# A graph network's attention layer: destination rows stored unscaled, their factor moved into the edge weights and the last root

### What does this kernel compute?

```python
def _layernorm(x, axis=-1, eps=1e-05):
    m = jnp.mean(x, axis=axis, keepdims=True)
    v = jnp.var(x, axis=axis, keepdims=True)
    return (x - m) / jnp.sqrt(v + eps)

def _L3_gnn_ref(feat, W, src, dst):
    ft = (feat @ W.T).reshape(N, H, D)          # H = 4, D = 32
    ft_src = ft[src]
    ft_dst = ft[dst]
    a = jnp.einsum('ehd,ehd->eh', ft_src, ft_dst) / jnp.sqrt(jnp.float32(D))
    m = jax.ops.segment_max(a, dst, num_segments=N)
    e = jnp.exp(a - m[dst])
    denom = jax.ops.segment_sum(e, dst, num_segments=N)
    sa = e / denom[dst]
    rst = jax.ops.segment_sum(ft_src * sa[:, :, None], dst, num_segments=N)
    return (rst + feat.reshape(N, -1, D)).reshape(N, H * D)
...
x = _layernorm(x + _L2_gnn_ref(x, L2_gnn_W, L2_gnn_b, src, dst), axis=-1)
x = _layernorm(x + _L3_gnn_ref(x, L3_gnn_W, src, dst), axis=-1)
```

### Which lines change?

The destination rows are stored after the bias and before any scaling, so the scaling of each quad on VectorE, its root on ScalarE and its reciprocal are gone. All roots and reciprocals of both ends are taken at once behind the loop. The factor of a destination row goes into `weight` (through `joined`, source reciprocal times destination root), and the final layer norm, which now works on rows that are too large by that root, gets an eps for each edge, `eps_last`, added to the sum of squares by one more small VectorE operation in each window. The gathers now wait for the store, and for the turn and the square of the quad that was in the slot.

```diff
@@ convolutions, sync @@
             for t in range(QUADS):
-                sp.wait_ge(dst_ready, t + 1)
+                sp.wait_ge(biased, QUADS + t + 1)
                 sp.dma_start(dst_rows[t, :, :], flat(far[t % RING])).then_inc(dst_stored[t % RING], 16)
@@ convolutions, gpsimd, destination gathers @@
                 if e % CW == 0:
                     wait(pool, dst_stored[(q - QUADS) % RING], 16 * ((q - QUADS) // RING))
+                if e % CW == 0 and q >= QUADS + RING:
+                    pool.wait_ge(turned, q - RING + 1)
+                    pool.wait_ge(end_sq, q - RING + 1)
@@ convolutions, scalar @@
-            def dst_root(t):
-                e = t * CW
-                act.wait_ge(end_total_ready, QUADS + t + 1)
-                nc.scalar.activation(end_total[:, 1, e:e + CW], end_total[:, 1, e:e + CW], ACT.Sqrt,
-                                     bias=g["eps_col"][:, 0:1], scale=1.0 / D).then_inc(dst_std_ready, 1)
-
             for q in range(2 * QUADS):
                 end_square(q)
-                if q > QUADS:
-                    dst_root(q - QUADS - 1)
...
-            dst_root(QUADS - 1)
-            nc.scalar.activation(end_total[:, 0, :], end_total[:, 0, :], ACT.Sqrt, bias=g["eps_col"][:, 0:1],
+            act.wait_ge(end_total_ready, 2 * QUADS)
+            nc.scalar.activation(end_total[:, :, :], end_total[:, :, :], ACT.Sqrt, bias=g["eps_col"][:, 0:1],
                                  scale=1.0 / D).then_inc(end_std_ready, 1)
@@ convolutions, vector @@
-            def dst_scale(t):
-                e = t * CW
-                dve.wait_ge(dst_std_ready, t + 1)
-                nc.vector.reciprocal(end_rstd[:, 1, e:e + CW], end_total[:, 1, e:e + CW]).then_inc(dst_rstd_ready, 1)
-                dve.wait_ge(dst_rstd_ready, t + 1)
-                dve.wait_ge(turned, QUADS + t + 1)
-                nc.vector.tensor_tensor(quad(QUADS + t), quad(QUADS + t),
-                                        end_rstd[:, 1, e:e + CW].unsqueeze(2).to_broadcast([P, CW, D]), ALU.mult
-                                        ).then_inc(dst_ready, 1)
-
...
                 if q > QUADS:
-                    dst_scale(q - QUADS - 1)
                     multiply_ends(q - QUADS - 1)
-            dst_scale(QUADS - 1)
             multiply_ends(QUADS - 1)
 
             dve.wait_ge(end_std_ready, 1)
-            ch.mark(nc.vector.reciprocal(end_rstd[:, 0, :], end_total[:, 0, :]))
+            ch.mark(nc.vector.reciprocal(end_rstd[:, :, :], end_total[:, :, :]))
...
+            nc.vector.tensor_tensor(joined[:, :], end_rstd[:, 0, :], end_total[:, 1, :], ALU.mult)
+            nc.vector.scalar_tensor_tensor(out=g["eps_last"][:, :], in0=end_total[:, 1, :], scalar=D * EPS / 4.0,
+                                           in1=end_total[:, 1, :], op0=ALU.mult, op1=ALU.mult)
             dve.wait_ge(lines_psum, 2)
...
-                    end_rstd[:, 0, half::2].unsqueeze(1).to_broadcast([P, HEADS, LINES]), ALU.mult)
+                    joined[:, half::2].unsqueeze(1).to_broadcast([P, HEADS, LINES]), ALU.mult)
@@ attention_sums @@
-                wait(act, total_ready, w - 1)
+                wait(act, raw_ready, w - 1)
...
-                nc.scalar.activation(std[:, window(w)], total[:, window(w)], ACT.Sqrt, bias=g["eps_quarter"][:, 0:1],
-                                     scale=1.0 / D).then_inc(std_ready, 1)
+                nc.scalar.activation(std[:, window(w)], total[:, window(w)], ACT.Sqrt, scale=1.0 / D
+                                     ).then_inc(std_ready, 1)
...
-                nc.vector.tensor_reduce(total[:, window(w)], square[w % 2][:, :, :], AXX, ALU.add
+                nc.vector.tensor_reduce(raw[:, window(w)], square[w % 2][:, :, :], AXX, ALU.add
+                                        ).then_inc(raw_ready, 1)
+                dve.wait_ge(raw_ready, w + 1)
+                nc.vector.tensor_tensor(total[:, window(w)], raw[:, window(w)], g["eps_last"][:, window(w)], ALU.add
                                         ).then_inc(total_ready, 1)
```

More of the change, by code:

```diff
@@ L206, in gnn_kernel @@
         half_centre = sb("half_centre", [P, P])
-        eps_quarter = sb("eps_quarter", [P, 1])
         eps_both = sb("eps_both", [P, 1])
@@ L243, in gnn_kernel @@
             base_pass(nc, locals(), x1n_t, u1_t, l1_rows)
-            with nc.sbuf_tensor("weight", [P, EDGE_COLS, HEADS], FP32) as weight:
+            with (nc.sbuf_tensor("weight", [P, EDGE_COLS, HEADS], FP32) as weight,
+                  nc.sbuf_tensor("eps_last", [P, EDGE_COLS], FP32) as eps_last):
                 convolutions(nc, locals(), l1_rows)
@@ L446, in _ @@
             nc.gpsimd.memset(g["eps_col"][:, :], EPS)
-            nc.gpsimd.memset(g["eps_quarter"][:, :], EPS / 4.0)
             nc.gpsimd.memset(g["eps_both"][:, :], EPS * EPS / 4.0)
@@ L1901, in attention_sums @@
         square = [sc.sb(f"square{s}", [P, CW, D]) for s in two]
-        total, std, rstd = (sc.sb(n, [P, g["EDGE_COLS"]]) for n in ("total", "std", "rstd"))
+        raw, total, std, rstd = (sc.sb(n, [P, g["EDGE_COLS"]]) for n in ("raw", "total", "std", "rstd"))
         base_in = [sc.sem(f"base_in{b}") for b in range(BASES)]
-        sq_ready, total_ready, std_ready, rstd_ready = (
-            sc.sem(n) for n in ("sq_ready", "total_ready", "std_ready", "rstd_ready"))
+        sq_ready, raw_ready, total_ready, std_ready, rstd_ready = (
+            sc.sem(n) for n in ("sq_ready", "raw_ready", "total_ready", "std_ready", "rstd_ready"))
         sums = EdgeSums(nc, g, sc, "s", g["out"], g["half_centre"], 0, rows, room,
@@ L2051, in convolutions @@
                                 "pe_step"))
-        dst_std_ready, dst_rstd_ready, dst_ready = (sc.sem(n) for n in ("dst_std_ready", "dst_rstd_ready", "dst_ready"))
         dst_stored = [sc.sem(f"dst_stored{r}") for r in range(RING)]
```

### What does the profiler show before the change?

How to read it: one execution, slowest core, us unless ns; L and a number is a source line. 1 busy time by engine, 2 the same in 40 slices (tenths; PEclk the granted TensorE clock), 3 DMA queues, 4 the chain that set the end, 5 groups by cost and what they waited for, 6 DMA issues and landing times. The chain is left out here.

```text
span 4407.2 us, 50574 instructions
## 1 busy us (share of the span) xinstructions
PE 2696.4 (61%) x13562; PEld 1956.0 (44%) x13582; DVE 2782.3 (63%) x6234; ACT 1853.9 (42%) x3663; POOL 2840.5 (64%) x2478
## 2 busy tenths in 40 slices
PE   7884789799999994444699960048200035444692
PEld 4454788754444443333698640035100024444461
DVE  4458976433333337888788787789358972455791
ACT  4550000045555557989533146643135653222241
POOL 6734766645555556730477588777888877765376
PEclk9997898999999995555799985579655566555796
DMA  9994458733333327989899689964479951222251
GB/s 337 394 385 69 70 129 234 215 150 134 138 139 134 134 110 293 349 324 346 311 399 393 148 219 356 357 240 115 67 195 313 369 177 53 74 91 84 91 178 61
DMA packets 401336, 922.90 MB, mean 209 GB/s; under 512 B 88471, under 2 KB 171818, under 8 KB 401082
## 3 DMA queue, kind: packets, MB, share of 16 engines
q1 hardware_dynamic: 218114, 701.96, 43.2%
q0 software_dynamic: 155232, 164.95, 17.1%
q10 hardware_dynamic: 27736, 53.12, 3.3%
HBM read 547.43 MB, written 374.83 MB: 209 GB/s over the span
## 5 line engine op out<-in xcount | busy, mean ns | idle before, releaser
L1688 PE MATMUL conv_psum<-conv_room,l_rows 128*128 128x256 f32 (+3 forms) x784 | 239.5, 450 | 362.3 <-DVE conv_room L1727 325.2
L768 POOL DMA_INDIRECT h<-l_rows,l_oi x196 | 341.1, 1740 | 183.0 <-DMA h<-l_rows,l_oi 73.1
L1580 POOL DMA_INDIRECT l_rows<-x1n,far_end x196 | 224.8, 1147 | 274.6 <-POOLq L262 215.2
L1672 POOL DMA_INDIRECT u<-l_rows,sort_own x196 | 320.0, 1633 | 93.5 <-issue 56.1
L1232 ACT ACTIVATE mlp_act<-mlp_p_z,t,a 128x512 f32<-128x512 f32 x392 | 283.6, 773 | 229.5 <-PE mlp_p_z L1272 229.5
L1672 POOL DMA_INDIRECT x<-l_rows,sort_own x196 | 339.5, 1732 | 62.8 <-issue 61.3
L1272 PE MATMUL mlp_p_z<-mlp_hT,W1T 128*128 128x512 f32 x784 | 370.4, 595 | 1.6 <-DVE mlp_hT L1184 1.6
L1281 PE MATMUL mlp_p_z<-mlp_act,W2T 128*128 128x512 f32 x784 | 368.8, 593 | 0.0
L1511 PE MATMUL out_p_r<-ident,out_rb 128*128 128x128 f32 x784 | 192.9, 428 | 267.8 <-ACT out_rb L1490 267.8
L1197 DVE BATCH_NORM_STATS2 mlp_stats<-mlp_z 128x512 f32 (+1 forms) x196 | 135.7, 692 | 340.2 <-ACT mlp_z L1243 340.2
L1688 PEld LDWEIGHTS conv_psum<-conv_room,l_rows 128*128 128x128 f32 x784 | 144.8, 195 | 452.9 <-issue 366.5
(11 more groups left out here) (347 smaller groups left out, 7806.9 us busy)
## 6 DMA issues: line engine op xcount, KB each, us to landing
h<-prep_xb ACTq DMA_DIRECT2D x98, 512.0 KB, 7.9
l_arena<-h SPq DMA_DIRECT2D x98, 512.0 KB
mlp_hb<-h SPq DMA_DIRECT2D x98, 512.0 KB, 3.7
z_t<-mlp_z POOLq DMA_DIRECT2D x98, 512.0 KB, 3.0
out_zb<-z_t SPq DMA_DIRECT2D x98, 512.0 KB, 6.5
x1n<-out_y SPq DMA_DIRECT2D x98, 512.0 KB, 5.1
base_qb<-x1n SPq DMA_DIRECT2D x98, 512.0 KB, 7.2
u<-base_ub SPq DMA_DIRECT2D x98, 512.0 KB, 6.0
```

The costliest lines, as they stand in the source:

```text
L768: pool.indirect_dma_start(table, bass.IndirectOffsetOnAxis(ap=oi[:, e:e + 1], axis=0), rows[:, e, :], None, compute_op=ALU.add).then_inc(a ...
L1580: pool.indirect_dma_start(rows[:, e, :], None, table, bass.IndirectOffsetOnAxis(ap=g["far_end"][:, 1, e:e + 1], axis=0)).then_inc(arrived[ ...
L1672: pool.indirect_dma_start(self.table, at, self.rows[:, e, :], None, compute_op=ALU.add).then_inc(self.added[c], 16)
L1688: last = nc.tensor.matmul(self.p_T[s][:, n * P:self.SPAN], rows[:, w * self.CW + n, :], self.same[s][:, self.BLOCK[n]:self.BLOCK[n + 1]], ...
```

### What were the times without the change?

| what | value |
|---|---|
| time, median of 3 | 4414.56 us (4413.15 to 4419.47) |
| the profiled execution's own time | 4408.93 us |
| its span | 4407.2 us |
| busy in the span: PE, DVE, ACT, POOL | 61%, 63%, 42%, 64% |
| destination gathers, first and last start | 3773.3 to 4057.4 us |
| last scope's scatters, first and last start | 4142.8 to 4390.1 us (register move), 4143.6 to 4396.7 us (the issue) |
| from 4145 to 4280 us (135 us): PE, DVE, ACT, POOL busy | 135.00, 123.14, 62.85, 103.51 us |

### Did it help?

The edit saved 1.1% of the run time.

| what | before | after |
|---|---|---|
| time, median of 4 runs each | 4417.02 us | 4371.1 us (4360.53 to 4375.84) |
| ratio | | 0.9893, 95% interval 0.9873 to 0.9914 |
| span of the profiled execution | 4407.2 us | 4358.8 us |

The kernel became 46 us faster, 1.1%. The forecast was 4390 us with a range from 4380 to 4399 us: the direction was right, and the gain was larger than the range held.

A forecast was written before the change was run, and what follows sets the result against it. GpSimd was taken to set the pace of the destination gathers, held by a ring-slot wait. From 4414.6 us, 27 for the wait and 1 behind the last quad come off and 3 of losses are added: 4390 us, range 4380 to 4399.

The forecast's parts named there:

- The wait itself: Destination gathers on GpSimd: the wait for a ring slot vanishes, 86.5 - 59.4 = 27.1 us saved.
- The two added semaphore waits of GpSimd: Destination gathers, two more waits in each quad: 0 to 4 us of the saving given back.
- the length of a gather: Destination gathers, 196 of 1.014 us: each may move by 0.02 us, 4 us either way.
- the stages ahead of the change: Everything before the destination gathers: the forecast sum has no term for it.
- The term for the last scope: Last scope: 0.2 to 0.3 us more VectorE in a window stays below the scatters' pace; 0 to 2 us lost.
- Its case for a slower kernel: Last scope: busier VectorE stretches each scatter by over 0.14 us, 29 us against 28 saved, about 4416 us; slower: 0.01.
- The tail: VectorE behind the last quad: three scalings go, 2.4 us; big reciprocal doubles, 1.37 us more; net 1 us saved.

### Why the gain came, and why it was larger than forecast

**The main cause is the time at which a destination quad is stored, not the work that was removed.** GpSimd gathers destination rows into a ring of four quads and paces that stage. Before, a quad was stored only after its scaling, and VectorE scaled a quad only after it had taken in the second one behind it; the gathers waited for the ring slot. With the store right behind the bias the stage went from 284.1 to 243.4 us. The kernel before with a fifth slot in the ring, and all of the scaling still there, needed 243.6 us for the stage and was 41 us faster than before. The kernel after with the store put late again, and no scaling, needed 278.8 us and kept only 12 us of its gain, all of it in the stages ahead of the gathers. With a late store the removed scaling was worth 5.3 us of the stage (284.1 to 278.8), with an early one or a fifth slot nothing.

**The wait itself was sized right.** The forecast took the idle time between the gathers, 86.5 us, less the plain issue of the source gathers, 59.4 us, and expected 27.1 us. Measured were 26.8 us (86.5 to 59.7). The two added semaphore waits of GpSimd, for which up to 4 us were set aside, cost nothing that shows.

**The step that failed: the length of a gather was taken as nearly fixed, 4 us either way.** It gave another 13.9 us (mean 1014 to 943 ns). A gather that starts while VectorE runs an operation with both inputs in SBUF is held until that ends: in the kernel before, all 68 gathers over 0.96 us ended 0.81 to 0.82 us behind the end of the bias or the scaling. The 39 that had the bias running just after their start took 1.16 us on the mean, the 34 with the scaling 1.10 us; the others took 0.94 us. How many are held does not follow from how much VectorE does but from the phase. The bias of a quad starts about 2.6 us behind the start of that quad's last gather, which is two gathers of 1.25 us and a little. Without the slot wait the second gather of the next quad has therefore just started, mostly 0.05 to 0.25 us before the bias, and is not held. The slot wait, before the first gather of a quad and 0.55 us on the mean (26.8 us over 49 quads), moved the second one into the bias (mean 1125 ns) and the third into the scaling (1059 ns). With a fifth slot the scaling stayed, the wait went, and the mean was 945 ns. Two spare adds on VectorE in each quad of the kernel after, both inputs in SBUF, made 32 of 196 gathers longer than 0.96 us, where there had been none, and the stage 5.8 us longer, at the same idle time. So a part of what a wait costs was booked as busy time, and the forecast, which counted only the idle column, could not see it. The mean was there to be questioned: the shortest and the median gather took 939 and 945 ns, the longest 1445.

The Trainium skill, in "SBUF — State Buffer", section "Who interferes with whom", says that a VectorE instruction with two SBUF inputs contends with a GpSimd instruction that reads SBUF, and one with a single SBUF input outside the two-port modes does not. This case's trace agrees for the destination gathers: 1.162 and 1.099 us under the two operations with both inputs in SBUF, 0.948 us under the product that reads PSUM, 0.944 us under the reductions. The same section also tells of a probe in which a `tensor_tensor` did not stall DMA, and infers why; here the added `tensor_tensor` operations did hold DMAs that GpSimd issued (0.996 us on the mean in place of 0.94), and the measurement decides. That the gather's reading of its row numbers is what is held was not isolated.

**The second step that failed: the stages ahead of the change were taken as untouched.** They ended 13.1 us earlier in the profiled run, the fastest of the four; by the medians their part is about 11 us (45.9 less the 35.3 below). The removed constant, one column, had moved the tiles of those stages by 32 bytes. With that column and its memset put back, unused, the kernel was 36 us faster than before in place of 46, which is what the stages at the change give alone (-40.7 + 0.3 + 5.2 - 0.1 = -35.3 us). In four traces with the new addresses the destination gathers start at 3760 to 3768 us, in three with the old ones at 3773 to 3779 us, and the base pass, which moves about 400 GB/s throughout, takes 275 to 279 us against 283 to 285. An unused column added to the kernel before, which moves the tiles 32 bytes the other way, brought only 4 us (ratio 0.999, interval 0.9981 to 0.9999): the first stage became as short as in the kernel after, the base pass did not. That addresses matter here is shown; which property of an address it is stays open.

**The term for the last scope had the right sign and was too small.** The forecast set 0 to 2 us for the busier VectorE, because it stayed below the scatters' pace, and it was 5.2 us (scatters 993 to 1020 ns). Its case for a slower kernel, scatters stretched by over 0.14 us each, named the right mechanism; the stretch was 0.027 us each. Without the small add in each window the scatters took 253.1 us again, the figure of before. The reason is again the phase: with the add, 9 scatters fall under the weighting of a window and take 1.37 us, and 29 under a compare and take 1.07 us, against none and one without it.

**The tail came out close.** Taking three scalings off VectorE and doubling the big reciprocal was to save 1 us behind the last quad. From the start of the bias of the last quad to the start of the logit scaling VectorE needed 9.28 us (4007.13 to 4016.41) in place of 9.99; the first scatter then came 0.8 us later in the last scope (24.75 in place of 23.93 us from the first weighting; the cause of that stays open), so that nothing was left of it.

**The sum.** Forecast: -27 - 1 + 3 = -25 us. Measured in the two traces: -26.8 (idle) - 13.9 (length of the gathers) + 0.3 + 5.2 - 0.1 - 13.1 (earlier stages) = -48.4 us. With the earlier stages at their old addresses the kernel took 4378.0 us, 2 us under the range, so the length of the gathers alone would have left the time at its edge; both missed terms together took it to 4371.1.

### What carries over to other kernels?

When one engine paces a stage and waits once in each round, price the wait by its idle time and then look whether the paced instruction's mean lies above its median: here a third of the wait's cost sat in longer gathers that the wait had pushed under VectorE's two-input operations. Before taking work off an engine to shorten such a wait, try what frees the slot earlier, a store behind the last write or one more slot in the ring: the fifth slot gave 41 us with one number changed. And a removed or added tile, however small, moves the tiles behind it, so a comparison of two kernels should keep the layout, or say what the layout alone does.

### What did the runs show of the hardware that was not expected?

- An indirect gather of GpSimd takes 0.94 us, and up to 0.52 us more if it starts while VectorE runs an operation whose two inputs are both in SBUF: it then ends 0.81 to 0.82 us behind the end of that operation (68 gathers in the kernel before, 29 with the late store, 32 with the added adds). One that starts 0.05 us ahead of such an operation keeps its 0.94 us, and the operation keeps its 0.69 us (kernel after).
- Under a VectorE compare of SBUF against a column (one SBUF tensor input) the scatters of the last scope are held as well: 1.058 us against 0.972 us in the kernel before (44 scatters). It is less because such a compare runs for only 0.48 us; a scatter that began 0.05 us into one took 1.27 us.
- In stages with all DMA engines busy, a shift of the streamed tiles by 32 bytes changed the rate: in the same window of the base pass three traces with the old addresses moved 393, 396 and 397 GB/s, four with the new ones 399, 402, 404 and 405 GB/s, and the one with one more column 399 GB/s, at the same granted clock (1.00) and with packets of the same mean size (3.35 KB). The 4 KB packets of queue q1, the busiest one, took 166.0, 166.4 and 167.0 ns on the mean with the old addresses, 161.5 to 163.9 with the new ones, and 165.2 with one more column.
